# Delta rule in four PSUM banks, batches of one half sharing a bank

## The diff under test

Batch b of a chunk keeps its keys, queries and state in half b // 2 of the partitions, where it was half b % 2. The two batches of one half are told apart by their columns in one PSUM bank, where they had a bank each. The sums of a pair then take one bank in place of two, and both pairs write their updates of the state to the same two banks, with one more wait for it. `from_state` has the tile positions (o * D, o * D), where it had (o * D, y * D).

```
...
         ui = K.sb(st, "ui", [P, 2, NP, 2, D])
         state = K.sb(st, "state", [P, 2, NP, 2, 2, D])
         do = K.sb(st, "do", [P, 2, GC, 2, C])
-        pU = K.ps(st, "pU", [P, NP, 2, 512])
-        pS = K.ps(st, "pSt", [P, NP, 2, 512])
+        pU = K.ps(st, "pU", [P, NP, 512])
+        pS = K.ps(st, "pSt", [P, 2, 512])
 
         p = K.signals.stage()
         s_z, s_kq, s_at, s_ea = p.sig(), p.sig(T), p.sig(T), p.sig(T)
...
 
         def sums(n):
 
-            return pU[:, n, :, 0:2 * D].rearrange("p o (x d) -> p o x d", x=2)
+            return pU[:, n, 0:4 * D].rearrange("p (y x d) -> p y x d", y=2, x=2)
 
         def updates(n):
-            return pU[:, n, 0, 2 * D:4 * D].rearrange("p (x d) -> p x d", x=2)
+            return pU[:, n, 4 * D:6 * D].rearrange("p (x d) -> p x d", x=2)
 
         def scores_of():
 
-            return pU[:, 0, 0, 4 * D:4 * D + H * CH].rearrange("p (h i) -> p h i", h=H)
+            return pU[:, 0, 6 * D:6 * D + H * CH].rearrange("p (h i) -> p h i", h=H)
 
         def on_sp():
             for u in range(GROUPS + 2):
...
                         sp.dma_start(mp[block(b), s, :, :, :].rearrange("p c h i -> p c (h i)"), units).then_inc(s_ld[s].sem, 16)
                         for n, x in enumerate((qT, kT)):
                             src = K.qk_d[n].rearrange("k (x d) t -> d (k x) t", d=D)[:, :, b * L + g * GC * CH:b * L + (g + 1) * GC * CH]
-                            sp.dma_start(x[half(b % 2), s, b // 2, :, :], src).then_inc(s_ld[s].sem, 16)
+                            sp.dma_start(x[half(b // 2), s, b % 2, :, :], src).then_inc(s_ld[s].sem, 16)
                         for n in range(2):
                             tok = K.qkv_d[1 + n, b * L + g * GC * CH:b * L + (g + 1) * GC * CH, :]
                             sp.dma_start(kv[block(b), s, n, :, :], tok.rearrange("(c i) f -> i c f", i=CH)).then_inc(s_ld[s].sem, 16)
...
             def keep_state(t, n):
                 after(dve, s_ku[n], t)
                 now, then = (state[:, (t + m) % 2, n, :, :, :].rearrange("p y x d -> p y (x d)") for m in range(2))
-                dve.tensor_tensor(then, now, pS[:, n, :, 0:2 * D], ALU.add).then_inc(s_st[n].sem, 1)
+                dve.tensor_tensor(then, now, pS[:, :, 0:2 * D], ALU.add).then_inc(s_st[n].sem, 1)
 
             def keep_out(t, n):
                 g = t // GC
...
                 after(pe, s_eo[0], t, 1)
                 for h in range(H):
                     for b in range(B):
-                        o = b % 2
-                        i = pe.matmul(scores_of()[block(b), h, :], kT[half(o), s, b // 2, h, tok], qT[half(o), s, b // 2, h, tok],
+                        o, y = b // 2, b % 2
+                        i = pe.matmul(scores_of()[block(b), h, :], kT[half(o), s, y, h, tok], qT[half(o), s, y, h, tok],
                                       start=True, stop=True, skip_group_check=True, tile_position=(o * D, b * CH))
                 i.then_inc(s_at.sem, 1)
 
...
                 after(pe, s_eo[n], t, 1)
                 for x in range(2):
                     for b in range(B):
-                        y, o = b // 2, b % 2
-                        both = kq[half(o), t % 4, y * H + 2 * n + x, o:o + 2, :].rearrange("p o i -> p (o i)")
-                        i = pe.matmul(sums(n)[half(y), o, x, :], both, state[half(o), t % 2, n, y, x, :],
-                                      start=(x == 0), stop=False, skip_group_check=True, tile_position=(o * D, y * D))
+                        o, y = b // 2, b % 2
+                        both = kq[half(o), t % 4, y * H + 2 * n + x, y:y + 2, :].rearrange("p o i -> p (o i)")
+                        i = pe.matmul(sums(n)[half(o), y, x, :], both, state[half(o), t % 2, n, y, x, :],
+                                      start=(x + y == 0), stop=False, skip_group_check=True, tile_position=(o * D, o * D))
                 i.then_inc(s_ks[n].sem, 1)
 
             def solve(t, n):
...
             def into_state(t, n):
                 s, c, _ = place(t)
                 after(pe, s_eu[n], t)
+                after(pe, s_st[1 - n], t, 1 - n)
                 for x in range(2):
                     for b in range(B):
-                        h, o = 2 * n + x, b % 2
-                        i = pe.matmul(pS[half(o), n, b // 2, x * D:(x + 1) * D], kv[block(b), s, 0, c, h * D:(h + 1) * D],
+                        h, o, y = 2 * n + x, b // 2, b % 2
+                        i = pe.matmul(pS[half(o), y, x * D:(x + 1) * D], kv[block(b), s, 0, c, h * D:(h + 1) * D],
                                       ui[block(b), t % 2, n, x, :], start=(x == 0), stop=True, skip_group_check=True,
                                       tile_position=(b * CH, o * D))
                 i.then_inc(s_ku[n].sem, 1)
```

## What the kernel has to compute

```
def step(S, inp):
    qi, ki, ui, wi = inp
    attn = jnp.tril(qi @ ki.transpose(0, 1, 3, 2))
    u_i = ui - wi @ S
    o_i = qi @ S + attn @ u_i
    return (S + ki.transpose(0, 1, 3, 2) @ u_i, o_i)
```

## The kernel as it stood

| what | value |
| --- | --- |
| median of 3 runs | 2194.4 us (2172.91 to 2196.41) |
| the profiled execution: its time, its span | 2176.15 us, 2174.4 us |
| granted TensorE clock over the span | 0.74 |
| busy share: PE, PEld, DVE, ACT | 66%, 48%, 68%, 40% |

### Profiler output for the unedited kernel

One profiled execution on the slowest core, in us unless ns is written; L12 is line 12 of the kernel. 1 busy time (PEld: TensorE's weight loads), 2 busy tenths in 40 slices (PEclk: granted clock), 3 DMA queues, 4 the chain that ended last, 5 costly groups with the idle time before them and its releaser, 6 DMA issues. The chain is left out here.

```text
span 2174.4 us, 44666 instructions
## 1 busy us (share of the span) xinstructions
PE 1438.9 (66%) x17466; PEld 1043.0 (48%) x17466; DVE 1486.1 (68%) x2769; ACT 870.3 (40%) x1776; POOL 538.6 (25%) x438
## 2 busy tenths in 40 slices
PE   2777788880274399999958999999997400362600
PEld 2444455550274377777746667667765300241400
DVE  3788888890899244544535788888875599995046
ACT  0566666660121122222205667777764100241400
POOL 0244444443000000000000223222231000473756
PEclk8899988995587555555558999999995555676865
DMA  8244443449964744444336455455412060131355
GB/s 121 92 148 145 148 148 130 148 147 156 215 156 120 209 127 130 126 120 131 89 77 136 113 140 144 125 138 146 119 52 70 29 193 0 51 100 40 101 149 185
DMA packets 456927, 267.02 MB, mean 123 GB/s; under 512 B 247856, under 2 KB 435408, under 8 KB 456208
## 3 DMA queue, kind: packets, MB, share of 16 engines
q1 hardware_dynamic: 420752, 226.90, 38.7%
q10 hardware_dynamic: 27552, 16.00, 3.4%
q0 software_dynamic: 8416, 21.28, 3.4%
HBM read 151.35 MB, written 112.72 MB: 121 GB/s over the span
## 5 line engine op out<-in xcount | busy, mean ns | idle before, releaser
L1202 POOL TENSOR_TENSOR pr<-br,wk 128x1024 f32<-128x1024 f32 x64 | 132.6, 2073 | 813.4 <-DVE wk L1319 651.2
L448 DVE SCALAR_TENSOR_TENSOR acc<-proj,cw,acc 128x512 f32<-128x512 f32 x288 | 271.3, 942 | 59.6 <-ACT acc L412 51.5
L515 PE MATMUL pP<-hT,wqkv 128*128 128x512 f32 x384 | 213.8, 686 | 67.7 <-ACT acc L412 53.2
L939 DVE SCALAR_TENSOR_TENSOR xx<-pU,nrk,kv 128x128 f32<-128x128 f32 x256 | 78.0, 346 | 179.8 <-PE pU L998 179.8
L1732 ACT ACTIVATE hgT<-pT,scT 128x128 f32<-128x128 f32 x128 | 51.7, 453 | 261.7 <-PE pT L1714 261.4
L917 ACT ACTIVATE ui<-pU 128x128 f32<-128x128 f32 x128 | 35.5, 278 | 288.7 <-PE pU L1009 288.7
L802 PE MATMUL pf<-vwin,band 128*96 128x88 f32 x512 | 79.5, 334 | 93.8 <-DMA band<-taps_d 93.8
L515 PEld LDWEIGHTS pP<-hT,wqkv 128*128 128x128 f32 x384 | 73.9, 214 | 133.0 <-ACT acc L412 58.8
L1468 PE MATMUL pM<-bT,w1b 128*128 128x512 f32 x256 | 135.8, 656 | 0.0
L802 PEld LDWEIGHTS pf<-vwin,band 128*96 128x96 f32 x512 | 78.4, 198 | 94.8 <-issue 50.8
L1633 POOL DMA_INDIRECT hg<-h_d,toku x64 | 63.3, 989 | 173.0 <-DVE keyu L1675 154.1
(11 more groups left out here) (226 smaller groups left out, 3749.6 us busy)
## 6 DMA issues: line engine op xcount, KB each, us to landing
qkv_d<-tm SPq DMA_DIRECT2D x48, 512.0 KB, 3.0
qk_d<-sil SPq DMA_DIRECT2D x32, 512.0 KB, 3.9
kv<-qkv_d SPq DMA_DIRECT2D x128, 128.0 KB, 3.1
br<-qkv_d SPq DMA_DIRECT2D x128, 128.0 KB, 3.0
xw<-in_x SPq DMA_DIRECT2D x16, 512.0 KB, 4.9
hT_d<-hT SPq DMA_DIRECT2D x16, 512.0 KB, 5.0
band<-taps_d SPq DMA_DIRECT2D x128, 64.0 KB, 2.1
qT<-qk_d SPq DMA_DIRECT2D x64, 128.0 KB, 3.1
```

Source lines behind the costliest of these rows:

```text
L448: dve.scalar_tensor_tensor(acc[:, m % 2, :], proj[:, m, at:at + WIN], cw[:, m, tap:tap + 1], acc[:, m % 2, :], ALU.mult, ALU.add).then_inc ...
L515: i = pe.matmul(pP[:, m % 2, :], wqkv[:, k, m // 2, (m % 2) * P:(m % 2 + 1) * P], hT[:, t % 2, k, :], start=(k == 0), stop=(k == KT - 1))
L939: i = dve.scalar_tensor_tensor(xx[:, t % 2, n, :, x, :], sums(n)[:, :, x, :], K.nrk[:, t, h:h + 1], values, ALU.mult, ALU.add)
L1202: pool.tensor_tensor(pr[:, t % 2, :, :, :, :].rearrange("p k h n d -> p (k h n) d"), groups(t), wk[:, t // GT % 2, t % GT, :, :, :].rearra ...
```

## Measured

Change in run time: +0.89%.

The changed kernel takes 2215.45 us (median of 21 runs, 2194.53 to 2233.42), the kernel before 2194.4 us (2172.91 to 2202.98, 21 runs). The ratio is 1.0089 with a 95% interval of 1.0061 to 1.0117: slower, by about 20 us or 0.9%. That is the forecast direction and under half of the forecast 50 us; the measured time lies in the range of 2196 to 2282 us. The profiled execution took 2203.29 us, with a span of 2201.4 us, 27 us over that of before, so its length alone overstates the change; what follows compares the stage and its groups.

A forecast was written before the change was run, and what follows sets the result against it. The prediction took TensorE, busy 44.31 of 47 us at a granted clock of 0.50, to bound the delta rule. 128 from_state groups at 0.46 us more each gave 59 us, taken as 50 after partial hiding: 2244 us, range 2196 to 2282.

The forecast's parts named there:

- The tile positions are what matters, not the banks: Whole diff: the tile positions coming with the banks matter; the new wait and reading sums from one bank cost nothing.
- Four tiles stream at once, and two take 0.46 us more a group: from_state (L998): four tiles work at once, about 115 ns of streaming each; two tiles double the stream, by 0.46 us.
- Neighbours in one tile hold up the others, for about 75 us: TensorE's queue: neighbouring same-tile matmuls holding up those behind cost a from_state group one stream more, sum nearer 75 us.
- 59 us of which a few turns at a higher clock hide a part, so 50: from_state in the delta rule: 128 x 0.46 = 59 us; higher-clock turns and a 0.18 us wait may hide part, so 50.
- The wait for VectorE ahead of the second from_state group of a turn: Ahead of the second from_state group on TensorE: a 0.18 us wait that may hide part of the 59 us.
- The rival, a clock above 0.50 for much of the stage: Delta rule: a fifth off each 5.6 us turn, ending near 2175 us, not slower; no chance of its own given.
- Its reason, that half of the array lies idle: from_state on TensorE: half of the array idle there gets the clock granted above 0.50 for much of the stage.

## Looking back

### Why the prediction was right in direction and wrong in size

The main cause of the measured outcome: from_state now runs in two tiles of the array where it ran in four, which makes each of its 128 groups 0.47 us longer at TensorE's lower clock level, about 60 us in all, and the granted clock of the stage rose with it from 0.52 to 0.70, which gave about two thirds of that back. The stage grew by 19 us, from 372.3 to 391.6. The two-tile part alone (update banks and wait as before) took 2213.8 us, as the whole change does (2215.5 us against 2194.4 before).

- **The tile positions are what matters, not the banks: right.** With the shared update banks and the added wait alone, the delta stage took 373.4 us against 372.3, at a clock of 0.56 against 0.52. The total of that kernel was 0.5% up (interval 0.15 to 0.83%), but the two-tile part without it is as slow as the whole change (ratio 1.0085 against 1.0089), so no share of the 20 us is seen for it.
- **Four tiles stream at once, and two take 0.46 us more a group: right.** The start of the group to the start of the next went from 0.63 to 1.10 us. The Trainium skill, TensorE: Matmul & The Clock Gate, Part 3, says that matmuls in distinct tiles of the array run concurrently; the trace agrees, with sixteen instructions of about 0.3 us each in 0.63 us. When the two idle tiles were filled with twins whose result nobody reads, the group took 1.11 us, no longer than without them.
- **Neighbours in one tile hold up the others, for about 75 us: not seen at that size.** That would have made a group longer by a further stream of about 0.115 us, to about 1.2 us, and it took 1.10. A smaller effect is there: with each from_state matmul of the kernel before followed by its twin in the same tile a group took 1.13 us, and 1.06 us with the whole group issued twice.
- **59 us of which a few turns at a higher clock hide a part, so 50: the step that failed.** The sum took the clock of 0.50 from the stage of the kernel before and let it stand. The trace after has it at 0.70, and the executions of the kernel after have a median of 0.759 over the whole span where those of before have 0.737. At the high level from_state costs 0.27 us more a group and not 0.47, and the groups beside it start their successors after 0.36 to 0.42 us and not 0.43 to 0.63. Waits apart, from_state took 32 us more in the stage and the other groups 37 us less, while the waits grew by 24. Only about 9 us were allowed for what turned out to be about 40 (60 of cost less the 19 by which the stage grew). The wait for VectorE ahead of the second from_state group of a turn, which was to hide a part, hid none: it grew from 9.2 to 14.6 us in all.
- **The rival, a clock above 0.50 for much of the stage, nearly cancels the cost: half right.** Its mechanism came, its size didn't. It assumed a fifth off each turn, 72 us in 64 turns of 5.6 us. About 41 us came back net, because a faster TensorE met new idle time: the stage's pauses without a wait in the profile grew from 14.9 to 30.7 us, and its wait for VectorE's scaling of the output from 9.2 to 14.6 us.
- **Its reason, that half of the array lies idle, isn't shown.** Filling the idle tiles took the span's clock to 0.741 and the time to 2263 us, which fits it. But from_state issued twice in all four tiles had 0.761, and a twin of each matmul in its own tile 0.770, with no tile idle. What the traces show is when the clock moves. In the kernel after it rose just behind a stretch in which TensorE was busy 3.87 of 4.00 us, and fell around the end of one in which it was busy 2.19 of 4.00 us. The third row is of the kernel before, where the clock stayed at the low level for 23 us more:

```profile
784.80:788.80 4.00, 3.87 (x116) 3.19 (x112) 1.96 (x6) 0.34 (x2) 0.00 (x0) 0.55 0.02 4
791.60:795.60 4.00, 2.19 (x80) 1.73 (x74) 1.56 (x5) 1.10 (x3) 0.00 (x0) 0.95 0.70 182
1048.00:1052.00 4.00, 4.00 (x128) 3.19 (x128) 2.34 (x8) 0.28 (x1) 0.00 (x0) 0.50 0.60 146
```

  (Columns: stretch, length, busy us of PE, PEld, DVE, ACT, POOL, granted clock, DMA share, GB/s.) The Trainium skill, TensorE: Matmul & The Clock Gate, Part 1, says that activity lifts the engine's clock from 1.2 to 2.4 GHz; the first two rows agree, and the third shows that TensorE can be busy all of 4.00 us without a rise. All 13 falls within the stage of the kernel after came behind a pause of 0.70 us or more in the 4 us before. The kernel before was busy 340.88 of 368 us in the stage, 93%, at a clock of 0.52, and the kernel after 87%, at 0.70. A share of busy time read off the profile doesn't tell which level is granted, and here the measurement decides.

Why the clock rose isn't settled. That longer streams with fewer breaks between groups raise it is the reading that fits most runs: over the span 0.759 to 0.770 for longer streams in two or in four tiles, 0.750 where half of the columns of weights went and a change of tile shape with them. It doesn't explain the 0.741 with the idle tiles filled, whose groups are as long.

### What to carry to other kernels

When a layout change moves small matmuls between tiles of the array, count the distinct tiles of each group before the banks or the instructions: halving them doubles the group's stream, here the whole group went from 0.63 to 1.10 us. Don't multiply that by the clock of the profile before if TensorE bounds the stage at its lower level: price the turn at both levels and let a shift between them into the range, as here a stage clock of 0.70 in place of 0.52 was worth about 41 us by estimate, against 60 us of cost. A kernel that fills the idle tiles with twins whose result nobody reads keeps the group's length and loses most of that clock: here it took 69 us more than the kernel before. That is not the bare cost either, as its pauses without a wait were 15 us longer than those of the kernel before.

### What the runs showed of the hardware that was not expected

- A stage in which TensorE is busy 93% of the time stayed at the lower clock level (0.52), and kernels with longer streams and more idle time (busy 81 to 87%) had 0.70 to 0.75 there.
- Work in idle tiles was free in TensorE's time (1.10 and 1.11 us a group) and yet the kernel took 48 us more, 2263 against 2215, with the stage's clock at 0.59 and not 0.70.
- Most pauses without any wait end a fixed while behind the start of a fetch of instructions. In this stretch of the kernel after, in the timeline of TensorE, the engine stood for 0.70 us amid one group:

```profile
1061.50 0.33 PE L1021 MATMUL pSt<-ui,kv 32*64 32x64 f32 x4
1062.53 0.45 PE L1021 MATMUL pSt<-ui,kv 32*64 32x64 f32 x12 [0.70 <-issue]
```

  One instruction packet is in the DMA view of 1058 to 1064 us, at about 1059.8 us, and of the stage's 24 pauses over 0.5 us without a wait 20 ended 2.2 to 3.0 us after such a packet began (10 of 13 before the change), with 92 packets in the 392 us of the stage. That the pause is a wait for it wasn't tested. The kernel that issued from_state twice had 59.9 us of pauses at a stage clock of 0.74, the one with the idle tiles filled, with as many instructions, 30 us at 0.59, and the kernel before 14.9 us at 0.52.
